# Longer rows for the setup's stores, key-major probabilities, VectorE's LayerNorm tiles in the first batch, and one sum and one side piece behind each quad's scores

## The diff under test

- The DRAM copy of M is laid out by chunk, so that one partition of a stage is one row of 4 batches x 4 heads x 77 elements (before: a row of 4 x 77 per batch). That of N is laid out key by key, so a row of a stage is 4 heads x 256 elements (before: 256).
- N's keys come key-major and head-minor, and so do the 1,232 columns of a probability tile: VectorE writes the shifted scores and reads the row sums with a stride of 16 elements. The loads of M take rows of 308 elements (before 1,232).
- In the first batch VectorE, and no longer GpSimd, makes the first four LayerNorm tiles, two each in quads 50 and 51.
- In the later batches one sum and one piece stand behind each quad, where two sums and two pieces alternated; the output tiles' pieces begin one quad earlier.

```diff
@@ -156,8 +156,8 @@
         b1_rows = sb("b1_rows", [FT, P])
         b1_sb = sb("b1_sb", [P, FT])
         b2_sb = sb("b2_sb", [P, C])
-        n_dram = nc.dram_tensor("n_rows_dram", (B, NKEY, C), F32, kind="Internal").ap()
-        m_dram = nc.dram_tensor("m_cols_dram", (B, C, NKEY), F32, kind="Internal").ap()
+        n_dram = nc.dram_tensor("n_rows_dram", (B, NK, H, C), F32, kind="Internal").ap()
+        m_dram = nc.dram_tensor("m_cols_dram", (CT * 4, P, B, 4 * NK), F32, kind="Internal").ap()
 
         PS = ctx.enter_context(nc.psum_tensor("PS", [P, 8, 512], F32))
 
@@ -189,24 +189,22 @@
 
 
 
-        Y_AT = (29, 33, 37, 41, 49, 57, 61)
+        Y_AT = (28, 32, 36, 40, 48, 56, 60)
         O_AT = (45, 47)
         TURN_AT = (53, 55)
         NORM_AT = 49
 
         def hidden_slots(q):
-            return ((0, 1, 2, 3), (4, 5), (6,), (7,))[q] if q < 4 else (q + 3, q + 4) if q < 28 and q % 2 else ()
+            return ((0, 1, 2, 3), (4, 5), (6,), (7,))[q] if q < 4 else (q + 4,) if q < 28 else ()
 
         def hidden_place(f):
             return PS[:, 6 if f == 1 else 7, :]
 
         def sums_behind(q, b):
-            if q >= QUADS or b == 0:
-                return (q - LAG,) if q >= LAG else ()
-            return (q - LAG, q - LAG + 1) if q >= LAG and q % 2 == 0 else ()
+            return (q - LAG,) if q >= LAG else ()
 
         def y_slots(q):
-            return [(t, q - at + i) for t, at in enumerate(Y_AT) if q in (at, at + 2) for i in range(2)]
+            return [(t, q - at) for t, at in enumerate(Y_AT) if at <= q < at + 4]
 
         def y_place(t, last):
             return PS[:, 4 + t % 2 if last else 7, 0:C]
@@ -323,13 +321,12 @@
                 if kind == "n":
                     done_n += 2
                     sp.wait_ge(once["n_out"], done_n)
-                    sp.dma_start(n_dram[i, 4 * part * NK:4 * (part + 1) * NK, :].rearrange("(h k) o -> k h o", h=4),
-                                 n_stage[st]).then_inc(stage_stored[st], 16)
+                    sp.dma_start(n_dram[i, :, 4 * part:4 * (part + 1), :], n_stage[st]).then_inc(stage_stored[st], 16)
                 else:
                     done_m += 4
                     sp.wait_ge(once["m_out"], done_m)
-                    sp.dma_start(m_dram[:, i * P:(i + 1) * P, 4 * part * NK:4 * (part + 1) * NK].rearrange("b p k -> p b k"),
-                                 m_stage[st].rearrange("p b h k -> p b (h k)")).then_inc(stage_stored[st], 16)
+                    sp.dma_start(m_dram[4 * i + part], m_stage[st].rearrange("p b h k -> p b (h k)")
+                                 ).then_inc(stage_stored[st], 16)
             for st in range(STAGES):
                 sp.wait_ge(stage_stored[st], 16 * stored_in(st, len(CHUNKS)))
 
@@ -344,10 +341,12 @@
                 after(sp, "norm", TH, b)
                 if b:
                     after(sp, "xo", T, b - 1)
-                sp.dma_start(Mb, m_dram[b].rearrange("(c p) k -> p c k", p=P)).then_inc(sem["mn_in"], 16)
-                sp.dma_start(Nb[:, 0:PT - 1, :], n_dram[b, 0:(PT - 1) * P, :]
-                             .rearrange("(i p) o -> p i o", p=P)).then_inc(sem["mn_in"], 16)
-                sp.dma_start(Nb[0:LAST - 1, PT - 1, :], n_dram[b, (PT - 1) * P:NKEY, :]).then_inc(sem["mn_in"], 16)
+                sp.dma_start(Mb.rearrange("p c (t k) -> p (c t) k", t=4), m_dram[:, :, b, :].rearrange("t p k -> p t k")
+                             ).then_inc(sem["mn_in"], 16)
+                n_rows = n_dram[b].rearrange("k h o -> (k h) o")
+                sp.dma_start(Nb[:, 0:PT - 1, :], n_rows[0:(PT - 1) * P, :].rearrange("(i p) o -> p i o", p=P)
+                             ).then_inc(sem["mn_in"], 16)
+                sp.dma_start(Nb[0:LAST - 1, PT - 1, :], n_rows[(PT - 1) * P:NKEY, :]).then_inc(sem["mn_in"], 16)
                 sp.dma_start(Nb[LAST - 1:LAST, PT - 1, :], bo.rearrange("(a c) -> a c", a=1)).then_inc(sem["mn_in"], 16)
                 if b:
                     store_out(b - 1, (0, TH, T))
@@ -423,14 +422,14 @@
                         pool.tensor_tensor(zt, zt, zt, ALU.mult).then_inc(sem["z_sq_pair"], 1)
                         if b and 8 <= q < 8 + 2 * T and q % 2:
                             add_b2(b - 1, (q - 8) // 2)
-                        if NORM_AT <= q < NORM_AT + TH:
+                        if b and NORM_AT <= q < NORM_AT + TH:
                             norm_tile(q - NORM_AT)
                 with pool.Else():
                     if b:
                         for t in range(T):
                             add_b2(b - 1, t)
                     pool.sem_inc(sem["z_sq_pair"], QUADS)
-                    for t in range(TH):
+                    for t in range(TH if b else 0):
                         norm_tile(t)
 
                 after(pool, "pv", QUADS, b)
@@ -831,6 +830,11 @@
                     after(dve, "std", 1, b)
                     dve.reciprocal(rstd[:, 0, 0:TH, 0], std[:, 0, 0:TH, 0]).then_inc(sem["rstd_ready"], 1)
 
+                def norm_first_half(tiles):
+                    after(dve, "rstd_ready", 1, b)
+                    for t in tiles:
+                        norm_tile(xb, "xhat1", 0, t)
+
                 def columns_again():
                     flat = feat.rearrange("p w g t j s -> p (w g t j) s")
                     dve.memset(flat[:, :, D + 3:S], 0.0)
@@ -887,6 +891,8 @@
                         norm_aggregate("stats", 0, 0, TH)
                     if q == O_AT[1] + 2:
                         scale_first_half()
+                    if b == 0 and NORM_AT < q <= NORM_AT + TH // 2:
+                        norm_first_half((2 * (q - NORM_AT) - 2, 2 * (q - NORM_AT) - 1))
 
                 steps_before = steps[0]
                 fast = load_flag(dve, b)
@@ -953,6 +959,8 @@
                         o_residual(p)
                     norm_aggregate("stats", 0, 0, TH)
                     scale_first_half()
+                    if b == 0:
+                        norm_first_half(range(TH))
                     assert steps[0] == steps_fast
 
                 def sc(t):
@@ -965,18 +973,20 @@
                     after(dve, "xmax", t + 1, b)
                     if t >= 3:
                         after(dve, "ptr", 3 * (t - 2), b)
-                    dve.tensor_tensor(prob[:, t % 3, 0:NKEY].rearrange("p (c h k) -> p c h k", c=4, h=4), sc(t),
+
+                    dve.tensor_tensor(prob[:, t % 3, 0:NKEY].rearrange("p (k c h) -> p c h k", c=4, h=4), sc(t),
                                       pmax[:, t % 2, :].rearrange("p (c h) -> p c h", c=4)[:, :, :, None]
                                       .to_broadcast([P, 4, 4, NK]), ALU.subtract).then_inc(sem["shifted"], 1)
 
                 def x_sum(t):
                     after(dve, "xexp", t + 1, b)
-                    pr = prob[:, t % 3, 0:NKEY].rearrange("p (h k) -> p h k", h=H)
-                    dve.tensor_reduce(psumr[:, t % 2, :], pr, AX, ALU.add).then_inc(sem["xsum"], 1)
+                    pr = prob[:, t % 3, 0:NKEY].rearrange("p (k h) -> p k h", h=H)
+                    dve.tensor_reduce(psumr[:, t % 2, :], prob[:, t % 3, 0:NKEY].rearrange("p (k h) -> p h k", h=H),
+                                      AX, ALU.add).then_inc(sem["xsum"], 1)
                     after(dve, "xsum", t + 1, b)
                     dve.reciprocal(pinv[:, t % 2, :], psumr[:, t % 2, :]).then_inc(sem["xinv"], 1)
                     after(dve, "xinv", t + 1, b)
-                    dve.tensor_tensor(pr, pr, pinv[:, t % 2, :, None].to_broadcast([P, H, NK]), ALU.mult
+                    dve.tensor_tensor(pr, pr, pinv[:, t % 2, None, :].to_broadcast([P, NK, H]), ALU.mult
                                       ).then_inc(sem["xnorm"], 1)
 
                 def x_residual(t):
```

## The program it belongs to

```python
x = x + attn(layernorm(x))           # 16 heads of 16; softmax(-arccosh(1 + 2*|q-k|^2 / ((1-|q|^2)(1-|k|^2))))
x = x + xattn(layernorm(x), ctx)     # 16 heads of 64 over 77 context keys of 192; + bo
x = x + ffn(layernorm(x))            # per batch one of 8 experts (top 1): relu(x W1 + b1) W2 + b2, 1024 hidden
```

## The kernel as it stood

| | us |
|---|---|
| median of 3 runs | 1390.84 (1388.17 to 1392.44) |
| profiled execution | 1392.22, its span 1390.4 |
| PE busy | 1336.3 (96%) |
| DVE busy | 1029.1 (74%) |
| ACT busy | 865.9 (62%) |
| POOL busy | 619.4 (45%) |
| DMA | 44.48 MB, 38,569 packets, 35,545 of them under 2 KB |

### One profiled run, no edit

The page is one execution under the profiler, slowest core; times in us unless marked ns, Lnnn a source line. Parts: engine busy times, 40 slices in busy tenths (PEclk is TensorE's granted clock), DMA queues, the critical chain, the costliest instruction groups (busy, mean ns, idle before and its releaser), DMA issues.

```text
span 1390.4 us, 27743 instructions
## 1 busy us (share of the span) xinstructions
PE 1336.3 (96%) x11656; PEld 667.7 (48%) x11656; DVE 1029.1 (74%) x1572; ACT 865.9 (62%) x904; POOL 619.4 (45%) x334
## 2 busy tenths in 40 slices
PE   7889999899999999999999999999999999999989
PEld 5662112377742233377662233268772223258737
DVE  1368999778768878777867878877868888967621
ACT  4539998733458888832448888843338888853310
POOL 1108988500148777700128877810107876920010
PEclk9999999999999999999999999999999999999989
DMA  6740000000220000010040000010040000000020
GB/s 173 240 156 1 2 1 1 2 1 0 67 73 2 2 2 17 2 46 1 0 139 1 2 2 16 2 47 0 1 138 2 2 2 17 2 17 1 1 65 31
DMA packets 38569, 44.48 MB, mean 32 GB/s; under 512 B 5633, under 2 KB 35545, under 8 KB 38425
## 3 DMA queue, kind: packets, MB, share of 16 engines
q1 hardware_dynamic: 38425, 42.48, 9.5%
HBM read 28.18 MB, written 14.29 MB: 31 GB/s over the span
## 4 chain that ended last, share of the span: by engine, by line
PE 80%; POOL 6%; DVE 5%; ACT 4%; issue 4%; DMA 1%; ACTq 0%; SPq 0%; POOLq 0%; DVEq 0%
PE PS L1314 14%; PE PS L1331 11%; PE PS L1440 10%; PE PS L1403 9%; PE PS L1253 8%; PE PS L1280 8%; POOL arena_t L423 4%; PE PS L1191 4%; PE PS L1426 2%; PE PS L1235 2%; ACT arena_t L541 2%; PE PS L1327 2%; PE PS L1220 2%; PE PS L1200 2%; POOL arena_w L415 2%
## 5 line engine op out<-in xcount | busy, mean ns | idle before, releaser
L423 POOL TENSOR_TENSOR arena_t<-arena_t 128x1024 f32<-128x1024 f32 x256 | 556.4, 2179 | 293.7 <-DVE arena_t L902 291.6
L549 ACT ACTIVATE arena_t<-arena_t 128x2048 f32<-128x2048 f32 x256 | 487.9, 1909 | 1.2 <-POOL arena_t L423 0.7
L902 DVE TENSOR_SCALAR arena_t<-PS 128x1024 f32<-128x1024 f32 x256 | 311.3, 1216 | 17.2 <-PE PS L1314 17.1
L1314 PE MATMUL PS<-kq 18*64 18x512 f32 (+1 forms) x4032 | 286.1, 614 | 21.4 <-ACT arena_t L541 17.0
L541 ACT ACTIVATE arena_t<-PS 128x512 f32<-128x512 f32 (+1 forms) x256 | 181.0, 707 | 125.0 <-PE PS L1314 121.4
L1331 PE MATMUL PS<-arena_t,v_aug 128*32 128x512 f32 x2048 | 252.9, 598 | 2.8 <-ACT arena_t L549 2.8
L900 DVE TENSOR_SCALAR arena_t<-PS 128x512 f32<-128x512 f32 x192 | 131.8, 687 | 86.0 <-PE PS L1314 84.6
L1314 PEld LDWEIGHTS PS<-kq 18*64 18x64 f32 (+1 forms) x4032 | 61.2, 131 | 208.1 <-issue 112.3
L399 POOL MEMSET arena_a<- 128x3328 f32 (+1 forms) x8 | 14.7, 1833 | 308.5 <-PE PS L1440 253.5
L1440 PE MATMUL PS<-arena_m,arena_a 128*128 128x256 f32 (+1 forms) x640 | 144.8, 380 | 0.4
L1403 PE MATMUL PS<-arena_m,x_xT 128*128 128x308 f32 x512 | 141.5, 424 | 2.5 <-DVE arena_t L968 2.5
(11 more groups left out here) (118 smaller groups left out, 1246.5 us busy)
## 6 DMA issues: line engine op xcount, KB each, us to landing
arena_m<-m_cols_dram SPq DMA_DIRECT2D x4, 1232.0 KB
arena_m<-n_rows_dram SPq DMA_DIRECT2D x4, 1152.0 KB
arena_w<-in_L_ffn_W_dram SPq DMA_DIRECT2D x4, 1024.0 KB, 8.8
arena_w<-in_L_ffn_W_dram SPq DMA_DIRECT2D x4, 896.0 KB, 4.7
m_cols_dram<-kq SPq DMA_DIRECT2D x4, 616.0 KB, 7.7
n_rows_dram<-kq SPq DMA_DIRECT2D x8, 308.0 KB
m_cols_dram<-arena_t SPq DMA_DIRECT2D x4, 616.0 KB, 8.0
n_rows_dram<-arena_t SPq DMA_DIRECT2D x8, 308.0 KB
```

The lines of the kernel that those rows point to most:

```text
L423: pool.tensor_tensor(zt, zt, zt, ALU.mult).then_inc(sem["z_sq_pair"], 1)
L549: act.activation(root[:, q % NBUF, :], root[:, q % NBUF, :], ACT.Sqrt, bias=-1.0).then_inc(sem["rooted"], 1)
L902: dve.tensor_scalar(root[:, q % NBUF, 2 * QW:4 * QW], PS[:, pair_bank(q):pair_bank(q) + 2, :].rearrange("p j q -> p (j q)"), 0.0, 1.0, ALU ...
L1314: mm = pe.matmul(PS[keys:keys + n, bank, :], kT[j * S:j * S + NF, g, kt * P + keys:kt * P + keys + n], qT[j * S:j * S + NF, g, qh * QW:(qh ...
```

## Timing with the edit

The kernel now needs 2.7% more time.

The changed kernel took 1426.14 us (median of 4 runs, 1424.52 to 1429.78) where the kernel before took 1390.17 us (median of 4; 1390.84 was that of the first 3): a ratio of 1.0267, 95% interval 1.025 to 1.0285, or 36 us slower. The prediction was 1383.3 us with a range to 1390. The profiled execution took 1429.78 us, its span 1428.0 us.

A forecast was written before the change was run, and what follows sets the result against it. TensorE was taken as the chain after setup and in later batches, with ScalarE, VectorE and GpSimd near full in the first batch. 1390.8 - 5.5 (setup) - 2 (first batch) = 1383.3 us, range 1375 to 1390.

The forecast's parts named there:

- I find no row that shows such a cost: Cross-attention probability tiles: no profile row was found showing that VectorE's passes with a 16-element stride take twice as long.
- the slower side: Whole kernel: the outcome that the change makes it slower, chance 0.10; strided passes were the strongest way there, near 1405 us.
- The slack of the tile: Cross-attention tile: VectorE's work of some 7 us was set against 9.6 us on TensorE.
- some 7 us: Cross-attention tile: VectorE's four passes and the rest of its work, within a 9.6 us tile on TensorE.
- passes twice as long: Cross attention: if strided passes doubled, VectorE would set the tile at about 10 us plus lost overlap, time near 1405 us.
- The setup's stores: Setup: rows four times as long shorten store issues and transfers, freeing stages in time; 5.5 us back, all on the path.
- The first batch: First batch, three engines near full: four LayerNorm tiles of 1.35 us leave GpSimd for VectorE; worth 2 us.
- the 0.41 us a tile: First batch: the cost to VectorE of each of the four LayerNorm tiles taken from GpSimd, about 0.41 us.
- The new order of sums and pieces: Later batches: one sum and one piece behind each scores is the same work on TensorE, so nothing comes back.
- The loads of M with short rows: Loads of the keys: they get shorter rows but have long slack; no cost was counted.

## Looking back

### Why the prediction was wrong

**The main cause.** The change makes two of VectorE's four passes over each cross-attention tile step 16 float32 elements (64 bytes) in SBUF. The subtraction of the maximum, which writes so, went from 1.44 to 2.25 us, and the row sum, which reads so, from 1.43 to 2.23 us. The stretches that hold these passes grew by 34.3 us of the 37.6 us between the two profiled spans. With the key-major order alone undone the kernel took 1391.8 us and not 1426.1; with the same order in pairs of heads, so that the step is 2 elements, it took 1392.2 us.

**"I find no row that shows such a cost": the strides were taken as free.** This step failed first. No row of the kernel before has a pass of this size with such a step, and that was read as a sign of no cost, with a chance of 0.10 for the slower side, where it only meant that the price was not known. The Trainium skill has a rule for such steps in "SBUF — State Buffer", the note on SBUF cachelines: lines of 16 bytes, two hits per line needed for full bandwidth. The trace agrees in kind: the row sum over successive elements 8 bytes apart cost nothing (1,428 ns), 16 bytes apart 2,351 ns and 64 bytes apart 2,226 ns. The same note gives 4 float32 as how far one can stride for free; here a step of 4 was the dearest and one of 2 was free, and the measurement decides.

**The slack of the tile was mis-sized.** The prediction set "some 7 us" of VectorE against 9.6 us of TensorE, and so gave passes twice as long a price of about 15 us; passes 1.56 times as long cost 34 us. But the passes do not run side by side with the rest of the tile. The chain after the change is one ring: maximum 1.45, subtraction 2.26, ScalarE's exponential 1.24, row sum 2.24, reciprocal 0.26, product 1.45, and then TensorE's first four transposes 0.66 and last score products 1.05, before the next maximum. It takes 10.80 us. Without the 1.6 us of strides it is 9.2 us against TensorE's 9.56, so there was some 0.4 us of slack and not 2.6. Of 1.6 us more work a tile, 1.2 us came out in the steady state, and 34.3 us over 32 tiles is 1.07 us each.

**The setup's stores, expected to give 5.5 us back, gave nothing that can be measured.** The mechanism was seen rightly: in the profile of before both evicting engines wait for stores, for 4.8 and 3.0 us, and in the profile after neither does. Its size was read from one execution, and set at 5.5 us where TensorE stood for 5.3 in all. In an execution with the same old stores and only the LayerNorm tiles moved the wait of TensorE behind the products was 1.9 us and not 5.3, with longer stores (512 and 1,232 elements) 1.7 us, and in the changed kernel 1.1 us were left. A lower clock came with the long wait: 0.76 on the mean from 56 to 70 us, and 1.00 in the other execution with the old stores. The stores and the new order of the sums by themselves took 1389.2 us beside 1388.9 us, a ratio of 1.0001 (0.9987 to 1.0015). The first quad began at 95.5 us in the profile of before and at 91.3 us in the changed kernel, but at 89.3 us in that other execution with the old stores. In the changed kernel's chain TensorE's products fill the stretch nearly alone, so what the shorter stores uncover is TensorE's own time. Rows of 1,024 elements for N were timed only in kernels that carry the strides.

**The first batch, expected to give 2 us back, lost 3.6.** Moving the four LayerNorm tiles alone from GpSimd to VectorE took 1392.7 us beside 1388.5 us (ratio 1.0026, 1.0011 to 1.004). The 2 us themselves come from no row. The step that failed is the 0.41 us a tile, taken from a stretch in which GpSimd is idle. In the changed kernel GpSimd's squaring ended at 225.07 + 4.66 = 229.73 us; the first tile, started at 227.90 beside it, took 1.98 us and ended 0.15 us later. The third, started at 231.89 beside a squaring that ended at 233.30, took 1.57 us and ended 0.16 us later. The second and the fourth, started behind these, took 0.40 us. By the Trainium skill, "SBUF — State Buffer", on its two separate sides, VectorE's operations in some modes and GpSimd share one pair of ports as a lock, held for a whole instruction. The trace fits that, though no run here took GpSimd's work away to show it. Then the place made it dear: the first two tiles stand ahead of the eviction of the finished sums that TensorE waits for, and it stood 2.3 us. Before, with GpSimd late instead, it did not wait for that eviction at all, only its weight load did, for 0.9 us. By itself the wait costs little: at a clock of 1.00 behind it the first batch's quads took 176.8 us with the tiles on VectorE and 175.5 us with them on GpSimd, all else equal. The rest of the 3.6 us goes with the clock: of the ten executions with only the tiles moved, the seven with a mean granted clock of 0.988 to 0.991 took 1391.8 to 1394.7 us, the three with 0.993 or 0.994 took 1388.1 to 1389.2.

**What held.** The new order of sums and pieces was forecast to give nothing: the quads of the later batches took 198.8 to 198.9 us against 198.9 to 199.0. The loads of M with short rows had slack: with them in place and only the key-major order undone the first cross attention to the end took 1120.8 us, and 1121.6 before.

### What to carry to other kernels

When a layout is changed for the sake of a DMA, price every engine pass that will walk it, and measure one such pass before counting on it: in float32 the row sum over a step of 2 elements was free here, and a step of 4 or 16, read or written, cost 56 to 65% more. Before calling an engine off the critical path, add up the whole ring that ties it to the others (here through ScalarE and TensorE's order of issue), not its busy time. And a wait of a few microseconds for a DMA, seen in one profile, is a sample and no mean.

### What was not expected of the hardware

- The cost of the step is not monotonic: 1,428 ns for 1,232 elements at 8 bytes, 2,351 at 16 and 2,226 at 64. The writing pass has the same shape: 2,363 ns at 16 bytes and 2,246 at 64. Why 16 bytes cost more than 64 is open.
- The fall of TensorE's clock behind the same wait of 2.3 us does not come each time. In the changed kernel, in the one with heads in the old order and in the one with a step of 4 elements the mean granted clock from 232 to 242 us was 0.53, 0.52 and 0.52, at or near the level of 1.2 GHz for most of it; in the kernels with pairs of heads and with the LayerNorm tiles alone, with the same wait, it stayed at 1.00. The first batch's quads took 181.0, 180.4 and 181.1 us with the fall, 176.8 and 177.2 without: about 4 us, in one execution and not in the other. Over all executions of these five kernels the mean granted clock was 0.991 or lower in 24 of 38, and in 5 of 48 of the kernels timed beside them without that wait (the kernel before, and the one with longer stores and the new order of sums alone). That this is the same fall each time is not shown, as one execution of each was profiled.
